# Graph attention over a sparse adjacency: small VectorE steps moved to GpSimd, negated scores, cell numbers in a mask row

### Which function is being tuned?

```python
h = jnp.maximum(_layernorm(x, axis=-1), 0.0)          # x: 8192 x 128, adj: 8192 x 8192 int32, sparse
def _L0_gnn_ref(input, W, a, adj, M):
    h = input @ W
    e = leaky_relu((h[:M] @ a_src)[:, None] + (h @ a_dst)[None, :], negative_slope=0.2)
    valid = (adj[:M] > 0) & (h.sum(axis=1) != 0)[None, :]
    att = softmax(jnp.where(valid, e, NEG), axis=1)
    att = jnp.where(valid, att, 0.0)
    L = valid.sum(axis=1)
    top = att.max(axis=1)
    attention = jnp.where(att >= 1e-4, att, 0.0) * L[:, None]
    attention = jnp.where((top > 1e-4)[:, None], attention, 0.0)
    return elu(h[:M] + attention @ h)
return x + _L0_gnn_ref(h, W, a, adj, 8192)
```

### What does the change do?

Seven things are changed. (1) Adding epsilon to the variance and negating the mean move from VectorE to GpSimd's root step. (2) The row scale and the diagonal matrix move to a GpSimd stage "scale". (3) For tiles 2 to 7 the clamp of "rank" moves to a GpSimd stage "clamp". (4) The scores are kept negated, so that the maximum becomes a minimum in one more column behind the scores; the leaky ReLU covers that column too, and ScalarE's exponential takes it as its bias. (5) The leftovers of decoding are collected in one tile and tested once, in a stage "room", instead of a reduce for each group; GpSimd copies each segment's eighth key there. (6) The cell numbers lie in the 128th row of the mask ring, written once at the start by eight small DMAs that ScalarE issues, so that the cell number matmul remains for tile 0 alone. (7) The sums for the flag leave by one DMA for each tile, and the flag is formed ahead of the last two ELU steps. The order tables of all engines are rewritten to fit. The VectorE tail of the change's order is

```diff
-        def clamped_at(i, count):
-            return clamped[:, i * count * P:(i + 1) * count * P]
+        def scores_of(t, first, count, and_least=0):
+            return zs[:, first * P + t:(first + count) * P + t + and_least]
+        def least_of(t):
+            return zs[:, LIST0[t + 1] * P + t:LIST0[t + 1] * P + t + 1]
+        def clamped_at(i, count, pitch=RANK_COLS):
+            return clamped[:, i * pitch:i * pitch + count * P]
         def ranks_of(t, first, count):
...
-            def sums(_):
-                sp.wait_ge(zs_ready, NCHUNK)
-                sp.wait_ge(max_ready, NTILE)
-                sp.dma_start(h_sums[:, :], zs[SPARE:P, :]).then_inc(h_sums_in, 16)
+            def sums(t):
+                sp.wait_ge(max_ready, t + 1)
+                sp.dma_start(h_sums[LIST0[t]:LIST0[t + 1], :], scores_of(t, LIST0[t], LISTS[t])[SPARE:P]).then_inc(h_sums_in, 16)
...
             def roots(j):
                 t, e0, count = CHUNKS[j]
                 es = slice(e0, e0 + count)
-                pool.wait_ge(var_ready, j + 1)
-                o.then(pool.tensor_tensor(root[:, es], var[:, es], power[:, 0:count], ALU.pow))
-                o.settle()
-                pool.wait_ge(less_ready, j + 1)
-                pool.tensor_tensor(shift[:, es], less_mean[:, es], root[:, es], ALU.mult).then_inc(root_ready, 1)
+                pool.wait_ge(stats_ready, j + 1)
+                o.then(pool.tensor_scalar(shift[:, es], mv[:, es, 0], -1.0, 0.0, ALU.mult, ALU.add))
+                o.then(pool.tensor_scalar(root[:, es], mv[:, es, 1], 1.0, LN_EPS, ALU.mult, ALU.add))
+                o.settle()
+                o.then(pool.tensor_tensor(root[:, es], root[:, es], power[:, 0:count], ALU.pow))
+                o.settle()
+                pool.tensor_tensor(shift[:, es], shift[:, es], root[:, es], ALU.mult).then_inc(root_ready, 1)
+            def over_of(n):
+                T, segs = len(GROUPS[n]), 2 * SEGS[n]
+                pool.wait_ge(keys_taken, 2 * GROUPS[n][-1] + 2)
+                pool.tensor_copy(by_tile(worst[:, NKEYS + KEYS0[n] // 8:NKEYS + KEYS0[n] // 8 + T * segs], n),
+                                 keys_of(n)[:, :, 0, 7:8 * segs:8]).then_inc(over_ready, 1)
+            def clamp(t):
+                pool.wait_ge(bounds_ready, GROUP_OF[t] + 1)
+                pool.wait_ge(half_ready, 1)
+                pool.wait_ge(ranked, RANKED[max(t - 2, BY_CHUNK[-1])])
+                pool.tensor_scalar(clamped_at(t % 2, LISTS[t]), edge_half[:, 0:LISTS[t] * P], bounds[:, 1, t:t + 1], bounds[:, 0, t:t + 1],
+                                   ALU.min, ALU.max).then_inc(clamped_ready, 1)
+            def scale(t):
+                rows, one = slice(0, SPARE), slice(t, t + 1)
+                pool.wait_ge(inv_ready, t + 1)
+                o.then(pool.tensor_scalar(gain[rows, one], inv[rows, one], THR, degree[rows, one] if t else row_bounds[rows, 2:3],
+                                          ALU.is_gt, ALU.mult))
+                o.settle()
+                if t >= 2:
+                    pool.wait_ge(att_ps_ready, LAST_CHUNK[t - 2] + 1)
+                pool.tensor_scalar(diag[rows, t % 2, 0:ROWS[t]], ident[rows, 0:ROWS[t]], gain[rows, one], inv[rows, one],
+                                   ALU.mult, ALU.mult).then_inc(diag_ready, 1)
             def finish(t):
                 b, rows = t % 2, slice(0, ROWS[t])
...
                 pool.wait_ge(expu_ready, t + 1)
                 pool.tensor_tensor(out_sb[rows, t, :], pos[rows, b, :], expu[rows, b, :], ALU.add).then_inc(out_ready, 1)
...
+            for k in range(HEAVY_COLS // CELLS):
+                nc.scalar.activation(heavy_w[:, k, :], ident[:, :], ACT.Copy, scale=float((CELLS << k) // 2)).then_inc(pack_ready, 1)
             for k in range(PACK):
-                nc.scalar.activation(pack_w[:, k, :], ident[:, :], ACT.Copy, scale=float((CELLS << k) // 2)).then_inc(pack_ready, 1)
+                nc.scalar.activation(pack_w[0:SPARE, k, :], ident[0:SPARE, :], ACT.Copy, scale=float((CELLS << k) // 2)).then_inc(pack_ready, 1)
+            act.wait_ge(row_filled, 5)
+            act.dma_start(pack_w[SPARE:P, :, :], cell_row[:, :, :]).then_inc(cells_in, 16)
+            act.wait_ge(pack_ready, HEAVY_COLS // CELLS + PACK + 2)
+            for slot in range(1, RING):
+                last_row = mask_ring[SPARE:P, slot, :].rearrange("p (k c) -> p k c", c=CELLS)
+                numbers = cell_no[0:2, :] if (slot - 1) % QUARTERS == 0 else cell_no[2:3, :].unsqueeze(1).to_broadcast([1, QC // CELLS, CELLS])
+                act.dma_start(last_row, numbers).then_inc(cells_in, 16)
             act.wait_ge(consts, CONSTS)
             def make_mask(t, c):
                 q = quarter_no(t, c)
                 wait_adj(act, q)
-                nc.scalar.activation(mask_ring[:, q % RING, :], adj_ring[:, q % RING, :], ACT.Sign,
-                                     bias=neg_half[:, 0:1]).then_inc(act_mask, 1)
+                rows = slice(0, SPARE if t else P)
+                nc.scalar.activation(mask_ring[rows, q % RING, :], adj_ring[rows, q % RING, :], ACT.Sign,
+                                     bias=neg_half[rows, 0:1]).then_inc(act_mask, 1)
...
                 act.wait_ge(max_ready, t + 1)
-                nc.scalar.activation(zs[0:SPARE, edges(t)], zs[0:SPARE, edges(t)], ACT.Exp, bias=neg_max[0:SPARE, t:t + 1],
+                of_rows = scores_of(t, LIST0[t], LISTS[t])[0:SPARE]
+                nc.scalar.activation(of_rows, of_rows, ACT.Exp, scale=-1.0, bias=least_of(t)[0:SPARE],
                                      accum_out=q_sum[0:SPARE, t:t + 1]).then_inc(q_ready, 1)
...
                 stand_apart(dve)
+                if n >= 2:
+                    dve.wait_ge(over_ready, n - 1)
...
-                    if k == 0:
-                        o.then(nc.vector.tensor_reduce(over[:, 0, of], left_bits, AX, ALU.max))
-                        o.then(nc.vector.tensor_reduce(over[:, 1, of], keys[:, :, 0, 7:K:8], AX, ALU.max))
                     o.settle(apart=True)
...
+                elif t in POOL_CLAMPS:
+                    dve.wait_ge(clamped_ready, POOL_CLAMPS.index(t) + 1)
+                    nc.vector.tensor_tensor(ranks_of(t, LIST0[t], LISTS[t]), clamped_at(t % 2, LISTS[t]), edge_half[:, 0:LISTS[t] * P],
+                                            ALU.is_equal).then_inc(ranked, 1)
+                    return
...
-                o.then(ins)
-                o.settle()
-                es = slice(e0, e0 + count)
-                nc.vector.tensor_scalar(var[:, es], mv[:, es, 1], LN_EPS, None, ALU.add).then_inc(var_ready, 1)
-                nc.vector.tensor_scalar(less_mean[:, es], mv[:, es, 0], -1.0, None, ALU.mult).then_inc(less_ready, 1)
+                ins.then_inc(stats_ready, 1)
...
-                nc.vector.tensor_scalar(zs[:, cols(e0, count)], z_ps[:, 0:count * P], s_own[:, t:t + 1], None, ALU.add, ALU.max,
-                                        accum_out=z_top[:, j:j + 1]).then_inc(zs_ready, 1)
+                least = least_of(t) if len(CUTS[t]) == 1 else z_top[:, j:j + 1]
+                nc.vector.tensor_scalar(scores_of(t, e0, count), z_ps[:, 0:count * P], s_own[:, t:t + 1], None, ALU.add, ALU.min,
+                                        accum_out=least).then_inc(zs_ready, 1)
             def row_max(t):
                 js = chunks_of(t)
                 dve.wait_ge(zs_ready, js[-1] + 1)
-                z_m = z_max[:, t:t + 1] if len(js) > 1 else z_top[:, js[0]:js[0] + 1]
                 if len(js) > 1:
-                    o.then(nc.vector.tensor_reduce(z_m, z_top[:, js[0]:js[-1] + 1], AX, ALU.max))
-                o.then(nc.vector.scalar_tensor_tensor(zs[:, edges(t)], zs[:, edges(t)], SLOPE, zs[:, edges(t)], ALU.mult, ALU.max))
-                o.settle()
-                o.then(nc.vector.tensor_scalar(m_slope[:, t:t + 1], z_m, -SLOPE, None, ALU.mult))
-                o.settle()
-                nc.vector.scalar_tensor_tensor(neg_max[:, t:t + 1], z_m, -1.0, m_slope[:, t:t + 1], ALU.mult, ALU.min).then_inc(max_ready, 1)
-            def keep(t):
-                rows = slice(0, SPARE)
+                    o.then(nc.vector.tensor_reduce(least_of(t), z_top[:, js[0]:js[-1] + 1], AX, ALU.min))
+                    o.settle()
+                all_of = scores_of(t, LIST0[t], LISTS[t], 1)
+                nc.vector.scalar_tensor_tensor(all_of, all_of, SLOPE, all_of, ALU.mult, ALU.min).then_inc(max_ready, 1)
+            def parts_of(t):
                 one = slice(t, t + 1)
                 dve.wait_ge(q_ready, t + 1)
-                o.then(nc.vector.tensor_scalar(bar[rows, one], q_sum[rows, one], THR, None, ALU.mult))
-                o.then(nc.vector.reciprocal(inv[rows, one], q_sum[rows, one]))
-                o.settle()
-                nc.vector.scalar_tensor_tensor(zs[rows, edges(t)], zs[rows, edges(t)], bar[rows, one], zs[rows, edges(t)],
```

(51 more changed lines are left out.)

191 lines of the change are left out of this document (90 added, 101 removed).

### Where does the old version spend its time?

One profiled execution on the slowest core, in us unless ns is written; L12 is line 12 of the kernel. 1 busy time (PEld: TensorE's weight loads), 2 busy tenths in 40 slices (PEclk: granted clock), 3 DMA queues, 4 the chain that ended last, 5 costly groups with the idle time before them and its releaser, 6 DMA issues.

```text
span 178.1 us, 2366 instructions; the slowest of 8 cores (171.7 to 178.1 us)
## 1 busy us (share of the span) xinstructions
PE 116.2 (65%) x546; PEld 61.7 (35%) x546; DVE 120.7 (68%) x592; ACT 116.1 (65%) x173; POOL 76.7 (43%) x131
## 2 busy tenths in 40 slices
PE   0075863867996757264949839689848777887500
PEld 0020221244432232032325415546445665556300
DVE  0058889988679551158995949998797899763060
ACT  6407536799877873299499988799638455862300
POOL 8893006343106878700447820488131667411110
PEclk9999997557658586758796996979996999996855
DMA  5699999999999999999999999511000010001000
GB/s 197 170 311 333 358 347 328 335 352 317 327 359 337 323 340 319 358 304 337 344 348 338 327 322 339 212 41 29 7 0 0 29 28 27 19 26 24 14 22 14
DMA packets 7772, 38.11 MB, mean 214 GB/s; under 512 B 1723, under 2 KB 2877, under 8 KB 3530
## 3 DMA queue, kind: packets, MB, share of 16 engines
q1 hardware_dynamic: 6506, 35.81, 58.9%
q0 software_dynamic: 1248, 2.11, 4.9%
HBM read 37.82 MB, written 0.52 MB: 215 GB/s over the span
## 4 chain that ended last, share of the span: by engine, by line
DVE 32%; DMA 26%; issue 14%; PE 9%; ACT 6%; SPq 4%; another core or an unknown queue 3%; POOL 3%; DVEq 0%; ACTq 0%; POOLq 0%
DMA adj_ring<-adj 26%; DVE V L806 4%; ACT mask_ring L646 3%; DVE work L938 3%; DVE bn L923 3%; DVE work L947 3%; PE bank L1158 2%; SPq L482 2%; PE bank L1231 2%; DVE top L836 1%; DVE mv L926 1%; PE bank L1260 1%; POOL work L612 1%; PE bank L1254 1%
## 5 line engine op out<-in xcount | busy, mean ns | idle before, releaser
L646 ACT ACTIVATE mask_ring<-adj_ring,neg_half 128x2048 bf16<-128x2048 int32 x33 | 65.6, 1995 | 20.8 <-DMA adj_ring<-adj 17.9
L1158 PE MATMUL bank<-mask_ring,pack_w 128*128 128x512 bf16 x132 | 50.4, 517 | 12.3 <-ACT mask_ring L646 9.9
L612 POOL DMA_INDIRECT work<-x,idx x39 | 40.1, 1027 | 33.2 <-DVE idx L917 22.1
L1158 PEld LDWEIGHTS bank<-mask_ring,pack_w 128*128 128x128 bf16 x132 | 12.5, 116 | 36.7 <-issue 19.4
L621 POOL TENSOR_TENSOR root<-var,power 128x3 f32<-128x3 f32 (+2 forms) x13 | 11.4, 876 | 29.6 <-DVE var L930 29.4
L669 ACT ACTIVATE work<-work,less_mean,root 128x128 f32<-128x128 f32 x39 | 16.2, 481 | 7.8 <-POOL less_mean L624 7.7
L806 DVE MAX8 V<-bank 128x8 f32<-128x64 f32 (+2 forms) x72 | 15.6, 281 | 4.4 <-issue 4.0
L1231 PE MATMUL bank<-xT,w_z 128*128 128x384 f32 (+2 forms) x26 | 16.1, 713 | 0.4 <-issue 0.4
L1241 PE MATMUL bank<-diag,work 127*128 127x127 f32 (+2 forms) x78 | 12.2, 295 | 2.1 <-DVE work L960 1.5
L938 DVE TENSOR_SCALAR_CACHE_REDUCE work<-bank,s_own 128x384 f32<-128x384 f32 (+2 forms) x13 | 8.0, 613 | 8.0 <-remote 5.7
L1241 PEld LDWEIGHTS bank<-diag,work 127*128 127x128 f32 x78 | 11.5, 212 | 5.3 <-issue 2.4
(11 more groups left out here) (155 smaller groups left out, 211.9 us busy)
## 6 DMA issues: line engine op xcount, KB each, us to landing
adj_ring<-adj SPq DMA_DIRECT2D x32, 1024.0 KB, 23.0
adj_ring<-adj_heavy SPq DMA_DIRECT2D x1, 1024.0 KB
work<-x,idx POOLq DMA_INDIRECT x39, 7.1
x_own<-x_rows SPq DMA_DIRECT2D x1, 576.0 KB, 18.1
out<-x_own SPq DMA_DIRECT2D x7, 63.5 KB
w_sb<-w SPq DMA_DIRECT2D x1, 64.0 KB, 4.7
out<-x_own SPq DMA_DIRECT2D x1, 59.0 KB
a_sb<-a SPq DMA_DIRECT2D x2, 0.5 KB, 6.3
```

The source lines that it names most:

```text
L612: pool.indirect_dma_start(out=G[:, e, :], out_offset=None, in_=x[:, :], in_offset=bass.IndirectOffsetOnAxis(ap=idx[:, e:e + 1], axis=0), b ...
L646: nc.scalar.activation(mask_ring[:, q % RING, :], adj_ring[:, q % RING, :], ACT.Sign, bias=neg_half[:, 0:1]).then_inc(act_mask, 1)
L1158: last = nc.tensor.matmul(bank, pack_w[:, c * (QC // CELLS) + k, :], of_bank(mask_ring[:, q % RING, k * CELLS:(k + 1) * CELLS], bk), start ...
```

### How long did it take before?

| what | before |
|---|---|
| median of three runs | 180.19 us (179.2 to 180.68) |
| the profiled execution's own time | 180.69 us |
| span of the slowest core (core 7) in it | 178.1 us (the eight: 171.7 to 178.1) |
| VectorE (DVE) busy | 120.7 us, 68% |
| TensorE (PE) busy | 116.2 us, 65% |
| ScalarE (ACT) busy | 116.1 us, 65% |
| GpSimd (POOL) busy | 76.7 us, 43% |
| chain that ended last | DVE 32%, adjacency DMA 26%, issue 14%, PE 9%, ACT 6%, POOL 3% |
| one indirect gather on POOL, x39 | 1.03 us |
| matmul of the cell numbers (L1156), x18 | 8.9 us |
| HBM read | 37.82 MB |

### Did it help?

The edit saved 0.58% of the run time.

The changed kernel takes 179.09 us against 180.19 us, medians of 20 runs each. Their ratio is 0.9942, with a 95% interval of 0.9914 to 0.997. So it is faster, but by 0.6%, where 2.5% was forecast. The profiled execution took 177.36 us, and its slowest core, core 0, has a span of 175.6 us.

What follows compares the result with a forecast made beforehand. After the adjacency stream ends near 118 us, VectorE and the chain through it were taken to set the time, with the store ending the kernel. 180.2 - 4 - 1 + 0.5 = 175.7 us, range 171.5 to 180.5.

Steps and rivals of the forecast that it cites:

- the main term of its sum: From 118 to 152 us, VectorE sets the pace; about half of 8.5 us taken from it lies ahead of the last gathers: 4 us.
- GpSimd has room: Behind the stream GpSimd, busy 17.6 of 34 us, can take VectorE's work; its extra instructions and queueing cost half a microsecond.
- The store ends the kernel, the flag gives nothing: At the kernel's end the last store still moves 20 GB/s after VectorE finishes, so moving the flag work counts nothing.
- GpSimd's queue: Strongest way to slower: ranks wait for clamps behind gathers and roots, 1 us at each of six, giving 184 us; slower 0.12.
- the last chain: Behind the last gathers, one serial chain loses two small instructions before the exponential, plus gain and diagonal: under 1 us together.
- the cell numbers: Dropping their matmul helps TensorE, which waits for masks while the stream runs, so nothing was counted.

### Why the prediction missed

The main cause: the change moves small steps to GpSimd, where they take up to 2.4 times as long and stand in one in-order queue with the gathers and the roots. With these steps put back on VectorE and the order of the rest kept, the kernel stood at 0.9881 of before (interval 0.9782 to 0.998) and not at 0.9942 (0.9914 to 0.997), and the stretch from the last mask to the last output add was 44.1 us and not 47.3 (means of eight cores; before it was 43.6). The two intervals of the time overlap; the stretch tells the two kernels apart. Of its 3.2 us about 2 are the steps by themselves, as cores of the two kernels with like TensorE clock differ by 1.5 to 2.4 us; the rest goes along with the clock, below. The prediction had 175.7 us, 2.5% below before; measured are 179.09, 0.6% below. The step of the prediction that failed is the main term of its sum, 4 us for work taken from VectorE.

- **VectorE is the full engine behind the stream, so work taken from it pays 4 us.** It was busy 29.9 of 34 us there, and fell to 23.6, so the removal happened. The 4 us didn't come: the stretch grew by 3.8 us. Taking 9.0 us from VectorE put 20.1 us on GpSimd, by the busy times of core 1 with the steps on either engine. In the 17 us from 139 to 156 that makes, first in the kernel before, then in the change, then in the change with the steps back (core 1; the columns are TensorE's matmuls and weight loads, VectorE, ScalarE and GpSimd, each with its instructions, then the granted clock):

```profile
139.00:156.00 17.00, 13.44 (x85) 10.27 (x85) 13.85 (x63) 10.84 (x32) 7.15 (x11) 1.00 0.09 26
```

```profile
139.00:156.00 17.00, 12.00 (x69) 9.54 (x70) 11.17 (x60) 9.05 (x28) 13.60 (x23) 0.84 0.10 26
```

```profile
139.00:156.00 17.00, 13.06 (x88) 9.81 (x88) 14.62 (x72) 10.25 (x31) 9.55 (x14) 1.00 0.10 28
```

  GpSimd is busy 7.15, 13.60 and 9.55 us, VectorE 13.85, 11.17 and 14.62. The load of VectorE was read rightly; what it feeds was not. The three gathers of a chunk, its root and its scale are a chain through GpSimd that passes there once for each tile; GpSimd's share of the chain that ended last rose from 3% to 22%.

- **GpSimd has room, so half a microsecond is subtracted.** The room was a mean over 34 us (17.6 busy), and the work comes in bursts. In the stretch the steps cost 1.7 us with the tables of before and 3.2 with the new ones, and about 2 with either among cores of like clock. The Trainium skill, page GPSIMD Engine Reference, section 4.1 Engine selection, has elementwise work on GpSimd about twice as slow as on VectorE for two-input operations and at roughly line rate for one-input ones. By that rule the clamps and diagonals, with one tensor input, would have stayed nearly the same; the traces show 370 against 655 ns (128 x 384) and 340 against 459 ns, so they don't agree with it for one-input operations of this size, and the small ones (the gain, 185 against 450 ns) come out at 2.4 times.

- **TensorE's clock was no term of the sum.** In the stretch from the last mask to the last output add TensorE spent 3.9 us at half clock (1.2 GHz and not 2.4) before, 12.4 in the change and 6.8 with the steps back, means of eight cores. Six matmuls of 127 x 118 take 1.60 us at half clock and 0.90 at full. The one core of the change with only 6.8 us at half clock took 45.4 us for the stretch, six cores with 13.7 took 47.7 to 47.8; with the steps back it was 43.0 at 6.4 and 46.2 at 13.7. So some 2 us of the stretch go along with the clock in either kernel. Whether the change brings the half clock about was not tested.

- **The store ends the kernel, the flag gives nothing.** Wrong for the kernel before. From the last output add to the end of the span it was 8.5 us and is 5.8, and the flag moved alone gave 1.5 of that. The rows read were right, the store does move until 173.9 us in the core read; but the span went on to 178.1, and those 4 us weren't asked after. They hold a second burst of transfers, which before came about 2 us behind the flag count and behind the store, and now begins while the store still runs. In a typical core of before that burst is six packets on the instruction queues, 0.06 MB, and nothing else. The Trainium skill, page Runtime: NRT & Kernel Launch, section Instruction fetch mechanics, says that a taken branch whose target isn't in the window held forces a fetch by DMA before execution goes on. The trace agrees as far as it goes: each engine branches on the flag, and instruction packets are what moves behind it. In the changed kernel the prediction's sentence has come true: the span ends 1.2 to 1.4 us behind the last packet of the store on every core. And the early flag gives 1.3 us more outside the spans: the time less the span of the slowest core was 3.0 us in the mean before and is 1.75.

- **The flag work moved away costs nothing.** This wasn't said but taken for granted. With the flag moved alone, its 1.9 us of small VectorE instructions landed between the last list and the next scores, the stretch grew by 2.0 us (with 7.0 us at half clock in it, 3.9 before), and the kernel stood at 1.0042 of before.

- **Order.** The prediction had the rewritten tables only as GpSimd's queue. They also had VectorE wait 11.3 us for gathers, none before. That looked like the cause in the trace and was not the main one: with the steps back on VectorE in the same order the waits were still 6.9 us and the kernel 1.2% below before; with the tables of before the waits were gone, and the kernel with its steps on GpSimd stood at 1.002. The stretch was 1.9 us longer with the new tables and the steps on GpSimd than with the tables of before, but that goes along with the clock (12.4 against 5.8 us at half clock, and 45.4 against 45.2 us on cores that both had 6.8), and the time went the other way, 0.9942 against 1.002. What the new tables win ahead of the last mask stays open. With the steps on VectorE they make no difference that can be told from noise.

- **The rest of the change.** Negated scores, the mask row and the single test are worth about 1.8 us of the stretch: 45.6 us with only the flag moved, 43.7 with all but the GpSimd steps and the new order. The prediction had under 1 us for the last chain and nothing for the cell numbers. They weren't told apart.

The stretch adds up so, in us: 43.6 before, +2.0 flag work in it, -1.8 the rest of the change, +1.7 steps on GpSimd, +1.9 new order with them (most of it with the clock), 47.3 up to rounding. From the last output add to the end of the span the change gives back 2.7, which makes +1.2 on the mean core, and outside the spans another 1.3, which makes about nothing. The measured 0.6% is a gain of the slowest core. How late the last mask starts on the slowest core differs between executions by more than that, so the size of the ratio is not explained to the last tenth.

### What carries over to other kernels?

Before a step moves to an engine with room, price it there by a row of that engine, and follow what else stands in its queue in the stretch that counts: here 9 us of one engine became 20 of the other, ahead of the gathers that everything waits for. Busy shares over tens of microseconds don't show such a queue; a timeline of the receiving engine between two fixed events does. Where long waits stand out after a change, take them away alone before believing them: here 11.3 us of them went with the order of before, and the kernel got no faster. And before the microseconds of a stretch are handed out to its steps, compare cores with the same granted clock, and compare with the time as well: here the clock made 2 us between cores of one kernel, and one pair of kernels stood the other way round in the time.

### What did the runs show of the hardware?

On this chip the same elementwise work took between 1.3 and 2.4 times as long on GpSimd as on VectorE (diagonal 127 x 127: 459 and 340 ns; clamp of 128 x 384 in 16 bits: 655 and 370 ns; gain 127 x 1: 450 and 185 ns), and each GpSimd gather of 128 rows held that engine 1.03 us in the kernel before and 1.08 in the change. Six matmuls of 127 x 118 in 32 bits took 0.90 us with the full clock granted and 1.60 with half of it. The span ended 5.2 to 5.8 us behind the flag count in the kernel before and 5.6 to 5.8 in the change. Before, the flag was what ended it: behind the last packet of the store the span went on for 3.7 to 4.4 us, in which instruction packets alone moved. In the change the last packet of the store came 1.2 to 1.4 us ahead of the end.
